# The order of the waits ahead of an instruction, in both passes of a scan mixer and a local-attention stack

## What was changed

At 35 steps of the two passes, on TensorE, ScalarE, VectorE and GpSimd, the `wait` and `wait_ge` calls ahead of the instruction stand in another order. No wait is added or removed and no instruction of work is changed. Where the step is used with several indices and the last signal differs between them, the order depends on the index. The cores of the diff, from both passes:

```diff
             def project_dt(s, slot, half):
+                banks.wait_free(pe, s, f"dt{half}")
                 wait(pe, h_cut, s, CHUNKS)
-                banks.wait_free(pe, s, f"dt{half}")
...
             def spread_b(s, slot, q):
+                slot_free(pe, s, q)
                 wait(pe, parts_done, s, 1)
-                slot_free(pe, s, q)
...
             def decays(s, slot, q):
-                wait(act, dt_done, s, d // 2 + 1)
                 if q in by_vector:
                     held, back = decay_ring.held[q]
                     wait(act, scan_done, s + back, held + 1)
@@
                     slot_free(act, s, q)
                     to = slots[q % 2]
+                wait(act, dt_done, s, d // 2 + 1)
...
             def scan_input(s, slot, q):            # VectorE
+                wait(dve, spread, s, by_vector.index(q) + 1)
                 wait(dve, u_done, s, d // 2 + 1)
-                wait(dve, spread, s, by_vector.index(q) + 1)
...
             def scan(s, slot, q):
-                wait(dve, decay_done, s, q + 1)
                 if q in by_vector:
                     wait(dve, input_vec, s, by_vector.index(q) + 1)
+                    wait(dve, decay_done, s, q + 1)
                     state_free(dve, s, q)
                 else:
+                    wait(dve, decay_done, s, q + 1)
                     wait(dve, input_pool, s, by_pool.index(q) + 1)
...
             def scan_input(s, slot, q):            # GpSimd
+                state_free(pool, s, q)
                 wait(pool, u_done, s, d // 2 + 1)
                 load_wait(pool, s, b_ring, b_loaded, k)
-                state_free(pool, s, q)
...
             def times_c(s, slot, q):
+                wait(pool, scan_done, s, q + 1)
                 load_wait(pool, s, c_ring, c_loaded, q // 2)
-                wait(pool, scan_done, s, q + 1)
...
             def mean(s, slot, layer, _):           # second pass, TensorE
+                psum.wait_free(pe, s, "mean")
                 pe.wait_ge(x2_added.sem, x2_added.at(s, 1))
-                psum.wait_free(pe, s, "mean")
...
             def upper_hidden(s, slot, layer, m):
-                act.wait_ge(h2_done.sem, h2_done.at(s, m + 1))
                 if m >= H_SLOTS:
                     act.wait_ge(h2_used.sem, h2_used.at(s, m - H_SLOTS + 1))
+                act.wait_ge(h2_done.sem, h2_done.at(s, m + 1))
...
             def normalise_qk(s, slot, layer, w):
+                dve.wait_ge(qk_rate_done.sem, qk_rate_done.at(s, w + 1))
                 dve.wait_ge(by_cos_done.sem, by_cos_done.at(s, w))
-                dve.wait_ge(qk_rate_done.sem, qk_rate_done.at(s, w + 1))
...
             def copy_k(s, slot, layer, w):
+                psum.wait_full(dve, s, f"k_t{w}")
                 if not (s == 0):
                     dve.wait_ge(masked_done.sem, masked_done.at(s - 1, PAIRS * min(w + 2, TILES)))
-                psum.wait_full(dve, s, f"k_t{w}")
...
             def mask_scores(s, slot, layer, w, g):
-                if g == 0:
-                    by_act, by_dve = probs_t_until(w - 2)
-                    dve.wait_ge(probs_t_act.sem, probs_t_act.at(s, by_act))
-                    dve.wait_ge(probs_t_dve.sem, probs_t_dve.at(s, by_dve))
                 for h in range(2):
                     psum.wait_full(dve, s, f"s{w}_{g}_{h}")
+                    if g == 0 and h == 0:
+                        by_act, by_dve = probs_t_until(w - 2)
+                        dve.wait_ge(probs_t_act.sem, probs_t_act.at(s, by_act))
+                        dve.wait_ge(probs_t_dve.sem, probs_t_dve.at(s, by_dve))
...
             def centre(s, slot, layer, _):
+                psum.wait_full(dve, s, "mean")
                 dve.wait_ge(x2_done.sem, x2_done.at(s, CHUNKS))
                 dve.wait_ge(stored.sem, stored.at(s if layer == 0 else BATCH))
-                psum.wait_full(dve, s, "mean")
```

More of the change, by code:

```diff
@@ L619, in cut_upper @@
             def cut_upper(s, slot, c):
+                wait(act, h_done, s, c + 1)
                 wait(act, z_full, s - 1, INNER_CHUNKS)
@@ L622, in cut_upper @@
                 wait(act, bc_full, s - 1, 1)
-                wait(act, h_done, s, c + 1)
                 nc.scalar.activation(h_upper[:, c, :].bitcast(F32R), bank(f"hT{c}"), ACT.Copy).then_inc(h_upper_done.sem, 1)
             def copy_x(s, slot, m):
+                wait(act, xs_full, s, m + 1)
                 wait(act, skip_begun, s - 2, 2)
-                wait(act, xs_full, s, m + 1)
                 nc.scalar.activation(xs[slot][:, m, :], bank(f"xs{m}"), ACT.Copy).then_inc(xs_done.sem, 1)
             def copy_z(s, slot, m):
+                wait(act, z_full, s, m + 1)
                 wait(act, gated_done, s - 2, INNER_CHUNKS)
-                wait(act, z_full, s, m + 1)
                 nc.scalar.activation(sz[slot][:, m, :], bank(f"z{m}"), ACT.Copy).then_inc(z_done.sem, 1)
@@ L641, in copy_bc @@
             def copy_bc(s, slot, _):
+                wait(act, bc_full, s, 1)
                 wait(act, bc_stored, s - 1, 1)
-                wait(act, bc_full, s, 1)
                 nc.scalar.activation(bc[:], bank("bc0")[0:2 * STATES, :], ACT.Copy).then_inc(bc_done.sem, 1)
             def upper_bc(s, slot, _):
+                wait(act, bc_full, s, 1)
                 wait(act, input_vec, s - 2, len(by_vector))
-                wait(act, bc_full, s, 1)
                 nc.scalar.activation(bc_parts[slot][0:32, :], bank("bc0")[0:2 * STATES, :], ACT.Copy).then_inc(parts_upper.sem, 1)
             def middle_bc(s, slot, _):
+                wait(act, parts_rest, s, 1)
                 wait(act, parts_done, s - 1, 1)
-                wait(act, parts_rest, s, 1)
                 nc.scalar.activation(bc_mid[:], bank("bc0")[0:2 * STATES, :], ACT.Copy).then_inc(parts_mid.sem, 1)
@@ L687, in square_tail @@
             def square_tail(s, slot, _):
+                wait(act, xc2_done, s, 1)
                 wait(act, h2_stored, s - 1, 1)
-                wait(act, xc2_done, s, 1)
                 nc.scalar.activation(sq2[:], xc2[:], ACT.Square).then_inc(sq2_done.sem, 1)
@@ L711, in cut_h @@
             def cut_h(s, slot, c):
+                wait(dve, h_upper_done, s, c + 1)
                 wait(dve, z_full, s - 1, INNER_CHUNKS)
@@ L715, in cut_h @@
                 wait(dve, bc_full, s - 1, 1)
-                wait(dve, h_upper_done, s, c + 1)
                 nc.vector.tensor_tensor(h_lower[:, c, :].bitcast(F32R), bank(f"hT{c}"), h_upper[:, c, :], ALU.subtract)\
@@ L720, in rest_of_bc @@
             def rest_of_bc(s, slot, _):
+                wait(dve, parts_upper, s, 1)
                 wait(dve, bc_done, s, 1)
-                wait(dve, parts_upper, s, 1)
                 rows = bank("bc0")[0:2 * STATES, :]
@@ L762, in residual @@
             def residual(s, slot, m):
+                wait(dve, out_full, s, m + 1)
                 wait(dve, x1_stored, s - 1, 1)
-                wait(dve, out_full, s, m + 1)
                 nc.vector.scalar_tensor_tensor(x1_t[:, m, :], bank(f"out{m}"), mod[:, 2 * MOD_GATE_A + m, bass.ds(s, 1)],
@@ L768, in centre_tail @@
             def centre_tail(s, slot, _):
+                wait(dve, mean2_full, s, 1)
                 wait(dve, h2_done, s - 1, CHUNKS)
                 wait(dve, x1_done, s, CHUNKS)
-                wait(dve, mean2_full, s, 1)
                 nc.vector.tensor_tensor(xc2[:], x1_t[:], bank("mean20").unsqueeze(1).to_broadcast([P, CHUNKS, SEQ]),
@@ L1469, in square_qk @@
             def square_qk(s, slot, layer, w):
-                act.wait_ge(qk_sum_done.sem, qk_sum_done.at(s, w))
                 for i, stem in enumerate("qk"):
                     psum.wait_full(act, s, f"{stem}{w}")
+                    if i == 0:
+                        act.wait_ge(qk_sum_done.sem, qk_sum_done.at(s, w))
                     nc.scalar.activation(qk_sq[:, i, :], psum.tile(f"{stem}{w}")[:], ACT.Square).then_inc(qk_sq_done.sem, 1)
@@ L1482, in copy_q @@
             def copy_q(s, slot, layer, w):
+                psum.wait_full(act, s, f"q_t{w}")
                 if not (s == 0):
                     act.wait_ge(masked_done.sem, masked_done.at(s - 1, PAIRS * (w + 1)))
-                psum.wait_full(act, s, f"q_t{w}")
                 nc.scalar.activation(q_t[:, :, w * P:(w + 1) * P],
@@ L1533, in square @@
             def square(s, slot, layer, _):
+                act.wait_ge(xc_done.sem, xc_done.at(s, CHUNKS))
                 act.wait_ge(x_out_done.sem, x_out_done.at(s))
-                act.wait_ge(xc_done.sem, xc_done.at(s, CHUNKS))
                 wait_spare(act, s, 5)
@@ L1541, in deviation @@
             def deviation(s, slot, layer, _):
+                psum.wait_full(act, s, "var")
                 act.wait_ge(xn_done.sem, xn_done.at(s))
-                psum.wait_full(act, s, "var")
                 nc.scalar.activation(rstd[:], psum.tile("var")[:], ACT.Ln, bias=eps_bias[:]).then_inc(ln_done.sem, 1)
@@ L1548, in affine @@
```

(44 more changed lines are left out.)

## What the kernel has to compute

```python
xz = einsum('bld,ed->ble', x, W_in); x_ssm, z = split(xz, 2)   # inner width 512
B_mat, C_mat = x_ssm @ W_B.T, x_ssm @ W_C.T                    # 16 states
dt = softplus(x_ssm @ W_dt.T + b_dt)
h_t = exp(min(dt_t * A, 20)) * h_{t-1} + dt_t * B_t * x_t      # scan over 512 tokens
y_t = sum_n h_t[n] * C_t[n]
out = ((y + x_ssm * D) * silu(z)) @ W_out.T * sigmoid(output_gate)
# stack, 2 layers: shift_token, qkv, l2norm, rotary, window attention (8 heads of 64, window 128),
# softmax, @ wo, residual, layernorm, @ w1 (2 x 682 columns), a * gelu(g), @ w2, residual
```

## Baseline

| what | before |
|---|---|
| time, median of 3 runs | 4399.67 us |
| time of the profiled execution | 4403.24 us |
| its span | 4399.8 us |
| TensorE matmul busy | 4072.5 us (93%) |
| VectorE busy | 3586.7 us (82%) |
| ScalarE busy | 2605.5 us (59%) |
| GpSimd busy | 2615.8 us (59%) |
| granted TensorE clock, mean | 0.979 |

### Profiler output for the unedited kernel

The page is one execution under the profiler, slowest core; times in us unless marked ns, Lnnn a source line. Parts: engine busy times, 40 slices in busy tenths (PEclk is TensorE's granted clock), DMA queues, the critical chain, the costliest instruction groups (busy, mean ns, idle before and its releaser), DMA issues. The chain is left out here.

```text
span 4399.8 us, 60024 instructions
## 1 busy us (share of the span) xinstructions
PE 4072.5 (93%) x19614; PEld 2632.5 (60%) x19614; DVE 3586.7 (82%) x5981; ACT 2605.5 (59%) x5703; POOL 2615.8 (59%) x1297
## 2 busy tenths in 40 slices
PE   7999999999999998569999999999999999999997
PEld 4444444444444443357777677777767777677775
DVE  4999999999999999578777777778777787777774
ACT  5677666666766665236555565655556565555654
POOL 3999999999999999343334343433334333343332
PEclk8999999999999999779999999999999999999998
DMA  2333333333333333320000000001110100001000
GB/s 94 111 120 116 120 117 120 118 122 116 118 118 120 123 123 110 109 90 15 30 15 23 22 15 30 15 30 49 64 35 20 39 20 31 28 25 34 20 31 23
DMA packets 118498, 295.02 MB, mean 67 GB/s; under 512 B 21208, under 2 KB 43664, under 8 KB 118192
## 3 DMA queue, kind: packets, MB, share of 16 engines
q1 hardware_dynamic: 114544, 290.37, 19.3%
q10 hardware_dynamic: 3648, 0.83, 0.1%
HBM read 248.52 MB, written 42.64 MB: 66 GB/s over the span
## 5 line engine op out<-in xcount | busy, mean ns | idle before, releaser
L812 POOL TENSOR_TENSOR a_state<-a_state,a_c_wide 128x1024 f32<-128x1024 f32 x512 | 1196.0, 2368 | 41.9 <-DVE a_state L754 41.9
L573 PE MATMUL a_y_sum<-a_state,a_ident 128*128 128x512 f32 x2048 | 950.0, 601 | 0.8 <-POOL a_state L812 0.7
L1640 POOL TENSOR_TENSOR b_scores<-b_scores,b_row_rate 128x1024 f32<-128x1024 f32 (+1 forms) x256 | 426.2, 1681 | 731.3 <-DVE b_row_rate L1755 731.3
L754 DVE TENSOR_TENSOR_SCAN a_state<-a_decay,a_slot 128x1024 f32<-128x1024 f32 x352 | 788.8, 2270 | 3.6 <-ACT a_decay L684 0.5
L1613 POOL TENSOR_TENSOR b_by_cos<-b_qk,b_rotary 128x1024 f32<-128x1024 f32 x128 | 308.7, 2412 | 601.0 <-DVE b_qk L1690 601.0
L1313 PE MATMUL b_bank<-b_w_qkv,b_hx_part 128*128 128x512 f32 x2304 | 625.7, 412 | 38.0 <-DVE b_qk L1690 17.8
L573 PEld LDWEIGHTS a_y_sum<-a_state,a_ident 128*128 128x128 f32 x2048 | 388.6, 192 | 408.1 <-issue 349.3
L1518 ACT ACTIVATE b_scores<-b_scores,b_row_bias 128x256 f32<-128x256 f32 (+1 forms) x1024 | 478.0, 471 | 205.8 <-DVE b_row_bias L1744 204.2
L684 ACT ACTIVATE a_decay<-a_dt,a_neg_a 128x512 f32<-128x512 f32 x704 | 458.8, 711 | 166.0 <-DVE a_state L754 165.8
L1424 PE MATMUL b_bank<-b_hn_part,b_w 128*128 128x512 f32 x2112 | 508.6, 398 | 7.2 <-DVE b_hn_part L1662 7.1
L1313 PEld LDWEIGHTS b_bank<-b_w_qkv,b_hx_part 128*128 128x128 f32 x2304 | 419.7, 192 | 157.6 <-issue 44.9
(11 more groups left out here) (201 smaller groups left out, 6783.2 us busy)
## 6 DMA issues: line engine op xcount, KB each, us to landing
a_c_wide<-bc_rows SPq DMA_DIRECT2D x256, 512.0 KB, 3.7
a_b_wide<-bc_rows SPq DMA_DIRECT2D x80, 512.0 KB, 4.7
b_hx<-stack_rows SPq DMA_DIRECT2D x64, 256.0 KB, 3.6
b_x_res<-stack_rows SPq DMA_DIRECT2D x32, 512.0 KB, 3.6
a_xt<-in_L_attn_x SPq DMA_DIRECT2D x16, 512.0 KB, 6.1
x_rows<-a_x_t SPq DMA_DIRECT2D x16, 512.0 KB, 5.3
stack_rows<-a_h_t SPq DMA_DIRECT2D x16, 512.0 KB, 5.2
stack_rows<-b_xc SPq DMA_DIRECT2D x16, 512.0 KB, 2.9
```

The source lines that it names most:

```text
L573: last = nc.tensor.matmul(y_sum[dd][:], ident[:], state[state_ring.slot[q]][:, i, :], start=False, stop=(j == GROUPS - 1 and i == GROUP - 1))
L754: nc.vector.tensor_tensor_scan(flat(h), flat(factor), flat(term), 0.0, ALU.mult, ALU.add).then_inc(scan_done.sem, 1)
L812: nc.gpsimd.tensor_tensor(h[:], h[:], c_wide[c_ring.slot[q // 2]][:], ALU.mult).then_inc(cmul_done.sem, 1)
L1640: nc.gpsimd.tensor_tensor(probs, probs, row_rate[:, w, at].unsqueeze(2).to_broadcast([P, 4, hi - lo]), ALU.mult)\
```

## Expected

Three engines in one loop were taken to bound the first pass, TensorE the second. Gains of 5 to 11 and 4 to 8 us made 9 to 19; after absorption 11 us came off, giving 4389 us, range 4368 to 4403.

## Timing with the edit

The edit hardly moved the run time (-0.49%).

| what | before | after |
|---|---|---|
| time, median | 4399.65 us (6 runs, 4396.44 to 4400.73) | 4378.36 us (6 runs, 4373.66 to 4379.42) |
| ratio after : before | | 0.9951, 95% interval 0.9941 to 0.9962 |
| span of the profiled execution | 4399.8 us | 4377.4 us |
| its own time | 4403.24 us | 4379.32 us |
| TensorE matmul busy | 4072.5 us | 4063.1 us |

The kernel became 21.3 us faster (0.49%). The instructions are the same in number, and the engines' busy times hardly move.

What follows compares the result with a forecast made beforehand.

Steps and rivals of the forecast that it cites:

- 11 us taken off: Whole kernel: 11 us deducted from the time, out of 9 to 19 at full effect, some being absorbed by the next engine's wait.
- the 9 to 19 us that the prediction had added up: Both passes: the sum of the gains at full effect, 5 to 11 us in the first, 4 to 8 in the second.
- What limits each pass: First pass: VectorE, GpSimd and TensorE in one loop without slack; second: TensorE; idle time of 146 us caps the gain.
- 0.03 to 0.06 us for each stop: Every stop really ending at the moved signal: saving estimated from the smallest thing VectorE records, a 0.06 us memset.
- 177 stops on the loop of the first pass, worth 5 to 11 us: First pass's loop: GpSimd's multiply 51, TensorE's spread 82, VectorE's product 23, GpSimd's product 21 stops; 5 to 11 us.
- The second pass, 4 to 8 us from a third of some 400 stops: Second pass: keys' copy, mean's subtraction and others on ScalarE; TensorE mostly has other ready work, so a third counts, 4 to 8 us.
- ScalarE's stops in the first pass are mostly slack: First pass, ScalarE: its stops were taken as mostly slack; no size of their own was given.
- The way to the other side: Order wrong for some uses, as the spread's two waits, or GpSimd and VectorE colliding: 8 us lost, 4408 us; slower over 0.2%: 0.10.

## Review

### Why the prediction was right or wrong

The main cause: behind the last signal an engine had to go through one more semaphore instruction before the instruction itself, and the change moved that in front of the signal, at ten steps that lie on the loop which limits their pass (five in the first pass: TensorE's spread of B, VectorE's product and scan, GpSimd's product and multiply by C; five in the second: the matmul and the subtraction of the mean, VectorE's sum of the rotated halves and copy of the keys, ScalarE's squares of q and k). The step from signal to start fell from 146 to 54 ns at TensorE's matmul of the mean, from 144 to 79 at GpSimd's multiply and from 106 to 38 at VectorE's copy of the keys. With one more satisfied semaphore instruction put in, the step at the mean grew to 257 ns and the kernel took 4414.73 us against 4398.15; with the ten steps alone it took 4381.34 us against 4399.53, with the 25 others alone 4397.67.

The Trainium skill (Perfetto Trace Analysis, sections on the sequencer-only instruction and on the DVE / Act engine instruction) has the sequencer ready for the next instruction only after it has waited for, executed and completed a sequencer-only one, while an engine instruction is pushed into a wait queue with its semaphore wait and leaves it once all are satisfied. The trace agrees: 38 ns from signal to start where VectorE's instruction carries the late wait, 107 where a semaphore instruction holds it, 205 where another stands between.

Point by point:

- **4389 us forecast, 4378.36 measured; faster.** The direction and the mechanism were right, the size was half: 11 us taken off, 21.3 came. Not all of the 21.3 is that mechanism. In the profiled executions, 22.3 us apart, the loop of the first pass and the steady part of the second give 15.0 (5.5 and 9.5), which lies inside the 9 to 19 us that the prediction had added up before it deducted for absorption. The other 7 us had no term in it: about 2.3 from fewer falls of the clock in the first pass, 1.6 ahead of the first sequence, 3.1 between the passes. No part of the prediction earned them; as far as it is concerned they are luck.
- **What limits each pass** (VectorE, GpSimd and TensorE in one loop in the first, TensorE in the second, a ceiling of 146 us): right. The ten steps on these loops gave the gain, and about 600 shortened stops of ScalarE, which is 59% busy, gave 1.9 us. The 22.3 us by which the profiled execution became shorter are 15% of that ceiling.
- **0.03 to 0.06 us for each stop: the term that was mis-sized.** It was read off the shortest recorded instruction, a memset of 0.06 us, because the prediction held that the step can't be read directly. The stops shortened by 0.06 us on ScalarE, 0.065 to 0.09 on GpSimd, 0.055 to 0.10 on VectorE, 0.09 on TensorE. On the limiting engines that is 1.2 to 2.2 times the middle of the estimate. The duration of an instruction that executes is not the time that the queue takes to get past a semaphore instruction: 42 ns up to its start, 50 in it and 45 behind it at the subtraction of the mean, against 38 without it. The price could have been read in the trace of the kernel before, from two kinds of stops on the same engine. Released by TensorE, ScalarE starts 37 ns after the signal at its copy of the turned scores, whose instruction carries the late wait, and 96 at its squares of q and k, where a semaphore instruction holds it. Released by VectorE, TensorE starts 56 ns after the signal at the matmuls that turn the scores and 147 at its spread of B.
- **177 stops on the loop of the first pass, worth 5 to 11 us.** At the measured sizes they are 51 x 0.065 + 82 x 0.090 + 23 x 0.069 + 21 x 0.090 = 14.2 us. The loop shortened by 0.346 us per sequence, 5.5 us over 16, so most of that sum did not reach it. My reading, which no run isolates, is that many stops stand beside one another and only one of them ends the wait. Too many stops at too low a price gave about the right sum: that was luck.
- **VectorE's stops behind its own instructions: missed.** The prediction counted stops in the list of waits, and these are not in it. The scan that follows VectorE's own product starts 90 ns after its end before the change and 34 after it, at two places of each sequence: 0.11 us of the 0.33 to 0.35 us that a sequence gains. In the second pass the sum of the rotated halves does the same, 104 ns of idle time before it and 34 after, at 84 of its 128 uses. In VectorE's timeline of the kernel before it is the gap between 2518.35 (2517.66 + 0.69) and 2518.45:

```profile
2517.66 0.69 DVE L1705 TENSOR_TENSOR b_qk_rot<-b_qk,b_rotary 128x512 f32<-128x512 f32 x1
2518.45 1.23 DVE L1711 TENSOR_TENSOR b_qk_rot<-b_qk_rot,b_by_cos 128x1024 f32<-128x1024 f32 x1
```

  and after the change 2502.32 to 2502.36:

```profile
2501.64 0.68 DVE L1711 TENSOR_TENSOR b_qk_rot<-b_qk,b_rotary 128x512 f32<-128x512 f32 x1
2502.36 1.23 DVE L1717 TENSOR_TENSOR b_qk_rot<-b_qk_rot,b_by_cos 128x1024 f32<-128x1024 f32 x1
```

- **The second pass, 4 to 8 us from a third of some 400 stops.** Its steady part gave 9.5 us. The keys' copy and the subtraction of the mean were named rightly; the mean's own matmul, whose 92 ns are over a third of the 0.26 us per layer application, was not counted. The other pieces are about 103 ns at the variance's matmul, behind the subtraction and the rotated sum, and about 63 at the matmuls that turn the scores.
- **ScalarE's stops in the first pass are mostly slack:** right. Left in the old order in both passes, they cost 0.02 us per sequence and 0.05 us per layer application.
- **The way to the other side** (an order that is wrong for some uses, or collisions, 8 us lost): not seen. Of the groups of stops with 14 or more before the change, none got longer by more than 1 ns. The spread's stops, where the last signal was feared to change from use to use, went from 82 of 147 ns to 68 of 57. No run puts a wrong order at a step of the loop by itself.

**Open.** The 3.1 us at the passage between the passes are in the full change's profile alone: with the ten steps alone the passage takes 153.5 us, with the 25 others 153.9, in the kernel before 153.3. The 1.6 us ahead of the first sequence are in all profiles in which the five steps of the first pass were changed (44.4 to 44.6 us) and in none of the others (46.1 to 47.4 us), although those steps come later. They go with the clock: the clock record has half the clock ahead of that matmul for 10.2 to 10.3 us in the four short profiles, 13.7 in the kernel before and with three steps of the second pass changed, and 17.1 in the two longest (47.1 and 47.4 us). Why the clock does this is open.

### What to carry to other kernels

Where an instruction has to wait for several semaphores, let it carry the one that is satisfied last itself, and put the satisfied ones ahead; each semaphore instruction left behind the late signal cost 55 to 111 ns here. What it costs can be read beforehand: compare, on the same engine, the step from signal to start where the instruction carries the late wait with the step where it doesn't. Only the stops on the loop that limits the stage pay: ten of 35 steps kept the time within 3 us of the full change, and the other 25 alone changed nothing that could be measured. They were found by comparing the same instruction's start in two traces position by position, not by the length of its wait. Look also at an engine's gaps behind its own work, which a list of waits on other engines does not show.

### What the hardware showed that I had not expected

A loop that gets 0.3 us shorter also changed how often TensorE's clock falls. In the first pass of the kernel before the granted clock drops to half (1.2 of 2.4 GHz) for a short stretch in some sequences. Busy time by window, the kernel before:

```profile
484.00:488.00 4.00, 3.76 (x10) 1.26 (x8) 4.00 (x3) 2.13 (x3) 4.00 (x3) 1.00 0.35 131
488.00:492.00 4.00, 2.41 (x6) 1.18 (x6) 4.00 (x4) 2.11 (x4) 4.00 (x3) 0.77 0.42 133
492.00:496.00 4.00, 4.00 (x8) 1.61 (x8) 4.00 (x2) 1.34 (x2) 3.14 (x2) 0.80 0.38 124
```

The same work with the first pass alone changed:

```profile
483.00:487.00 4.00, 2.35 (x8) 0.73 (x7) 4.00 (x3) 2.16 (x4) 4.00 (x3) 1.00 0.22 62
487.00:491.00 4.00, 4.00 (x11) 1.77 (x10) 4.00 (x4) 0.90 (x2) 3.30 (x3) 1.00 0.28 102
491.00:495.00 4.00, 3.58 (x12) 1.41 (x11) 4.00 (x3) 3.16 (x9) 4.00 (x2) 1.00 0.37 125
```

In both TensorE has just been idle for a good part of 4 us (busy 2.41 and 2.35); in the one the clock falls (0.77 and 0.80 in the mean of the stretches), in the other it stays at 1.00. The matmuls that add up the states take 1057 ns there and 592 ns here, and such a sequence ends 1.1 us later than its like. Between 150 and 1,700 us of the span the clock record has six such falls before, four after, three in the runs with the first pass alone, without ScalarE and with the ten steps, eight with one semaphore instruction more. In the three profiles with an unchanged scan loop (before, the three steps, the 25 steps) five of them recur at the same times within 1.2 us: 490, 705, 1026, 1347 and 1668 us. So of the first pass's 8.1 us about 2.3 are two falls fewer, and part of what the run with one more instruction lost is two falls more. These counts are of one execution each; the medians of the times need not follow them. My reading, which no run isolates, is that a fall depends on when the idle time of a sequence comes, and that this shifts with the length of the loop. It is a bonus here and no merit of the order.
